# Realigned operands, padded bias rows and a reordered head in an eight-core LSTM kernel

## What was changed

- Two unused tiles go in: 896 bytes per partition ahead of `x_tile`, and 960 ahead of `m_hi`. Everything behind each of them moves.
- `bias_hi`, `bias_lo` and `pick` get 128 partitions in place of 4; VectorE first clears the two bias tiles, and GpSimd fills all of `pick`. The bias products thus run over 128 rows, of which 124 are zero.
- h(1) is turned by four transposes on TensorE (`turn_h(1)`, between x parts of gates I and F of step 2), not by blocks through memory.
- The head is put in another order: the products of x(1) for the first two chunks of gate C are grouped by kind, one blank product is moved behind the first bias product, the five blank products ahead of `x_part(0, I)` go, and ScalarE and VectorE take the splits, seeds and gates of the head in another order. The first h parts (t = 1) go by halves of the chunks.
- In step 1 ScalarE rounds h(1) ahead of the basis tables, and VectorE's low part of h(1) comes behind two column folds.

```diff
@@ -137,6 +137,7 @@
         y_offset = sb("y_offset", [P, T, 2])
 
         X_FIRST, X2_RING, Y_RING = 4, 3, 2
+        sb("fill_operands", [P, 224])
         x_tile = sb("x_tile", [P, X_FIRST, D])
 
         left_hi = [sb(f"left_hi{i}", [P, KC, P], F32R) for i in range(2)]
@@ -153,9 +154,9 @@
 
         with ExitStack() as loading:
             bias_row = sb("bias_row", [4, H], F32, loading)
-            bias_hi = sb("bias_hi", [4, H], F32R, loading)
-            bias_lo = sb("bias_lo", [4, H], F32R, loading)
-            pick = sb("pick", [4, 4, P], F32R, loading)
+            bias_hi = sb("bias_hi", [P, H], F32R, loading)
+            bias_lo = sb("bias_lo", [P, H], F32R, loading)
+            pick = sb("pick", [P, 4, P], F32R, loading)
         with ExitStack() as folding_rows:
             stage = [sb(f"stage{r}", [P, KC, 512], F32, folding_rows) for r in range(2)]
             real_sum = sb("real_sum", [P, D], F32, folding_rows)
@@ -181,6 +182,7 @@
         with ExitStack() as folding:
             f_hi = sb("f_hi", [P, KC, D], F32R, folding)
             f_raw, f_lo = raw_and_rounded("f_lo", [P, KC, D], folding)
+        sb("fill_matrix", [P, 240])
         m_hi = sb("m_hi", [P, KC, D], F32R)
         m_raw, m_lo = raw_and_rounded("m_lo", [P, KC, D])
 
@@ -215,7 +217,7 @@
         BLOCK = 32
         NB = P // BLOCK
         turned_by_dma = {("x", t) for t in range(3, T)}
-        turned_by_dma |= {("h", t) for t in range(1, T - 1)}
+        turned_by_dma |= {("h", t) for t in range(2, T - 1)}
         turned_by_dma |= {("x2", t) for t in range(T - 1)}
         tile_of = {"x": xn, "h": h_tile, "x2": x2}
 
@@ -251,6 +253,7 @@
 
         pick_filled = sem("pick_filled")
         pick_ready = sem("pick_ready")
+        bias_cleared = sem("bias_cleared")
         bias_hi_ready = sem("bias_hi_ready")
         bias_lo_ready = sem("bias_lo_ready")
         bias_spread = sem("bias_spread")
@@ -341,7 +344,7 @@
                 return list(zip((F, O), HALVES))
             return [(LATE_BANKS[max(0, t - (T - LATE))], slice(0, D))]
 
-        WARM_PRODUCTS = 6
+        WARM_PRODUCTS = 5
 
         G_ORDER = (2, 0, 1, 3)
 
@@ -418,8 +421,6 @@
             sp.dma_start(t_hi_raw[:], basis_hi).then_inc(basis_hi_loaded, 16)
             sp.dma_start(t_lo_raw[:], basis_lo).then_inc(basis_lo_loaded, 16)
             load_x(4)
-            write_blocks("h", 1)
-            read_blocks("h", 1)
             write_blocks("x", 3)
             read_blocks("x", 3)
             sp.wait_ge(edge_placed, 1)
@@ -541,8 +542,14 @@
                 c_products(0, 1)
                 pe.wait_ge(seeded[C], 1)
                 pe.wait_ge(x_hi_ready, 2)
-                c_products(1, 0)
-                c_products(1, 1)
+                bank = psum[:, bank_of(1, C), :]
+                for k in range(KC // 2):
+                    add_to(bank, left_hi[1][:, k, :], w_hi[C][:, k, :])
+                for k in range(KC // 2):
+                    add_to(bank, left_hi[1][:, k, :], w_lo[C][:, k, :])
+                pe.wait_ge(x_lo_ready, 2)
+                for k in range(KC // 2):
+                    add_to(bank, left_lo[1][:, k, :], w_hi[C][:, k, :])
                 spread_bias(I)
                 c_products(0, 2)
                 spread_bias(O)
@@ -556,13 +563,14 @@
                 load, bank = ("u", g), psum[:, g, :]
                 hi, lo = left_hi[0], left_lo[0]
                 pe.wait_ge(h_hi_ready, t)
-                for k in range(KC):
-                    if t == 1:
-                        wait_split_hi(load, k)
-                    add_to(bank, hi[:, k, :], u_hi[g][:, k, :])
-                pe.wait_ge(h_lo_ready, t)
-                for k in range(KC):
-                    add_to(bank, lo[:, k, :], u_hi[g][:, k, :])
+                for ks in (range(KC // 2), range(KC // 2, KC)) if t == 1 else [range(KC)]:
+                    for k in ks:
+                        if t == 1:
+                            wait_split_hi(load, k)
+                        add_to(bank, hi[:, k, :], u_hi[g][:, k, :])
+                    pe.wait_ge(h_lo_ready, t)
+                    for k in ks:
+                        add_to(bank, lo[:, k, :], u_hi[g][:, k, :])
                 for k in range(KC):
                     if t == 1:
                         wait_split(load, k)
@@ -633,10 +641,12 @@
                 pe.matmul(bank, row, bias_hi[:], start=True, stop=False)
                 pe.matmul(bank, row, bias_lo[:], start=False, stop=True).then_inc(bias_spread, 1)
 
-            def turn_h0():
-
-                pe.wait_ge(h_ready, 1)
-                pe.wait_ge(bias_ready, SPREAD_ORDER.index(F) + 1)
+            def turn_h(t):
+
+                pe.wait_ge(h_ready, t + 1)
+                if t == 0:
+                    pe.wait_ge(bias_ready, SPREAD_ORDER.index(F) + 1)
+                at_least(pe, h_lo_ready, t)
                 turn(H_BANK, h_tile, h_turned)
 
             def make_g():
@@ -665,17 +675,17 @@
             pe.wait_ge(bias_hi_ready, 1)
             pe.wait_ge(bias_lo_ready, 1)
             spread_bias(C)
+            fill(1, H_BANK)
             pe.wait_ge(ident_ready, 1)
             turn_first_x()
             fill(3, H_BANK)
             first_c_parts()
-            fill(5, X_BANK)
             x_part(0, I)
             x_part(1, I)
             x_part(0, O)
             turn_x(2)
             x_part(1, O)
-            turn_h0()
+            turn_h(0)
             x_part(1, F)
             for t in range(1, T):
                 for g in (C, I, F):
@@ -686,6 +696,8 @@
                 if t < T - 1:
                     x_part(t + 1, C)
                     x_part(t + 1, I)
+                    if t == 1:
+                        turn_h(1)
                     x_part(t + 1, F)
                     if t == 2:
                         make_m()
@@ -856,26 +868,27 @@
             act.wait_ge(minus_half_ready, 1)
             act.activation(warm[:], minus_half[:], ACT.Sigmoid).then_inc(warm_ready, 1)
             act.wait_ge(bias_loaded, 16)
-            act.copy(bias_hi[:], bias_row[:]).then_inc(bias_hi_ready, 1)
+            act.wait_ge(bias_cleared, 2)
+            act.copy(bias_hi[0:4], bias_row[:]).then_inc(bias_hi_ready, 1)
             keep_bias(C)
             first_x_hi()
             weight_hi(("w", C), 0)
             weight_hi(("w", C), 1)
             seed(1, C)
+            weight_hi(("w", C), 2)
             x_hi(1)
-            weight_hi(("w", C), 2)
             weight_hi(("w", C), 3)
             keep_bias(I)
-            weight_hi(("w", I), 0)
             keep_bias(O)
             seed(1, I)
+            weight_hi(("w", I), 0)
+            keep_bias(F)
             weight_hi(("w", I), 1)
-            keep_bias(F)
             gate(0, C)
+            weight_hi(("w", O), 0)
+            gate(0, I)
             seed(1, F)
             seed(1, O)
-            gate(0, I)
-            weight_hi(("w", O), 0)
             tanh_c(0)
             weight_hi(("w", O), 1)
             weights_hi(("w", F))
@@ -920,16 +933,16 @@
                 if t == 4:
                     x2_hi_part(3)
                 if t == 1:
+                    edge_row()
+                if t < T - 1:
+                    h_hi(t)
+                if t == 1:
+                    f_hi_part(0)
+                    f_hi_part(1)
                     act.wait_ge(basis_hi_loaded, 16)
                     act.copy(t_hi[:], t_hi_raw[:]).then_inc(t_hi_ready, 1)
                     act.wait_ge(basis_lo_loaded, 16)
                     act.copy(t_lo[:], t_lo_raw[:]).then_inc(t_lo_ready, 1)
-                if t < T - 1:
-                    h_hi(t)
-                if t == 1:
-                    edge_row()
-                    f_hi_part(0)
-                    f_hi_part(1)
                 if t == 2:
                     m_sin_part(0)
                     for n in range(KC):
@@ -1182,23 +1195,26 @@
                 dve.tensor_sub(m_lo[:, d, :], m_raw[:, d, :], m_hi[:, d, :].bitcast(F32)).then_inc(m_lo_ready, 1)
 
             dve.memset(blank_hi.bitcast(F32)[:], 0.0).then_inc(blank_ready, 1)
+            dve.memset(bias_hi.bitcast(F32)[:], 0.0).then_inc(bias_cleared, 1)
+            dve.memset(bias_lo.bitcast(F32)[:], 0.0).then_inc(bias_cleared, 1)
             x_stats(0)
             dve.wait_ge(bias_hi_ready, 1)
-            dve.tensor_sub(bias_lo[:], bias_row[:], bias_hi.bitcast(F32)[:]).then_inc(bias_lo_ready, 1)
+            dve.tensor_sub(bias_lo[0:4], bias_row[:], bias_hi.bitcast(F32)[0:4]).then_inc(bias_lo_ready, 1)
             x_norm(0)
             x_stats(1)
             x_lo(0)
+            weight_lo(("w", C), 0)
             x_norm(1)
-            weight_lo(("w", C), 0)
             weight_lo(("w", C), 1)
+            weight_lo(("w", C), 2)
             x_lo(1)
-            weight_lo(("w", C), 2)
             weight_lo(("w", C), 3)
             weights_lo(("w", I))
             x_stats(2)
+            weight_lo(("w", O), 0)
             cell_ic(0)
```

(4 more changed lines are left out.)

## The computation

```python
def step(carry, xp_t):                       # xp_t = layernorm(x)[t] @ w + bias
    h_prev, c_prev = carry
    g = xp_t + h_prev @ u
    gates = sigmoid(g[:, :3 * H]); c_cand = tanh(g[:, 3 * H:])
    ig, fg, og = gates[:, :H], gates[:, H:2 * H], gates[:, 2 * H:]
    c = fg * c_prev + ig * c_cand
    h = og * tanh(c)
    return (h, c), h                         # 8 steps from h = c = 0

x = x + layernorm(hs)
y = real(ifft(fft(layernorm(x)) @ w_complex)) + ffn_bias   # w_complex: sparse 512 x 512
x = x + layernorm(y)
```

## The kernel as it stood

| | us |
|---|---|
| time, median of 3 runs | 221.37 (221.25 to 221.97) |
| profiled execution, its own time | 221.88 |
| its span on the slowest core | 220.2 |
| TensorE matmuls busy | 212.7 (97%) |
| VectorE / ScalarE / GpSimd busy | 143.0 / 95.2 / 35.7 |
| chain that ended last: TensorE's share | 82% |

### Its profile

The page is one execution under the profiler, slowest core; times in us unless marked ns, Lnnn a source line. Parts: engine busy times, 40 slices in busy tenths (PEclk is TensorE's granted clock), DMA queues, the critical chain, the costliest instruction groups (busy, mean ns, idle before and its releaser), DMA issues.

```text
span 220.2 us, 2782 instructions; the slowest of 8 cores (218.8 to 220.2 us)
## 1 busy us (share of the span) xinstructions
PE 212.7 (97%) x957; PEld 172.5 (78%) x957; DVE 143.0 (65%) x299; ACT 95.2 (43%) x152; POOL 35.7 (16%) x56
## 2 busy tenths in 40 slices
PE   7999999999999999999999999999999999999990
PEld 5557888888789889888888888888888888888880
DVE  3636589999896593754793299716980387225964
ACT  3558669763574503434411453146311642236060
POOL 4100000314000040000050003300330014001283
PEclk9999999999999999999999999999999999999999
DMA  5999999943310033322234214350236002310024
GB/s 119 190 302 264 327 352 301 341 191 95 88 64 0 3 93 96 112 85 45 74 115 137 58 51 108 130 143 0 69 106 162 0 23 78 85 58 0 0 81 157
DMA packets 20536, 25.89 MB, mean 118 GB/s; under 512 B 2085, under 2 KB 11557, under 8 KB 20266
## 3 DMA queue, kind: packets, MB, share of 16 engines
q1 hardware_dynamic: 20226, 25.31, 38.6%
q10 hardware_dynamic: 296, 0.40, 0.5%
HBM read 18.89 MB, written 6.82 MB: 117 GB/s over the span
## 4 chain that ended last, share of the span: by engine, by line
PE 82%; DVE 6%; POOL 4%; DMA 3%; issue 2%; ACT 1%; SPq 1%; POOLq 0%; DVEq 0%
PE psum L497 71%; PE psum L622 2%; POOL y_late L1330 2%; PE psum L580 2%; PE psum L578 2%; PE psum L579 2%; DMA gate_c<-blocks_h 2%; DMA blocks_h<-gate_io 1%; PE psum L633 1%; SPq L383 1%; POOL y_rstd L1311 1%; PE psum L466 1%; DVE x_bn L957 1%; DVE h_tile L1042 1%; PE psum L634 1%
## 5 line engine op out<-in xcount | busy, mean ns | idle before, releaser
L1311 POOL TENSOR_TENSOR h_rstd<-h_ve,minus_half 128x1 f32<-128x1 f32 x8 | 5.3, 663 | 94.9 <-DVE h_ve L961 94.9
L1311 POOL TENSOR_TENSOR x_rstd<-x_ve,minus_half 128x1 f32<-128x1 f32 x16 | 13.6, 848 | 33.1 <-DVE x_ve L961 33.1
L1004 DVE TENSOR_TENSOR left_lo<-xn,left_hi 128x512 fp32r<-128x512 f32 x5 | 3.5, 690 | 22.6 <-ACT left_hi L747 22.6
L784 ACT COPY psum<-bias_all 128x512 f32<-128x512 f32 x28 | 16.5, 591 | 0.8
L497 PE MATMUL psum<-w_hi,left_hi 128*128 128x512 f32 x60 | 16.7, 395 | 0.0
L497 PE MATMUL psum<-w_hi,left_lo 128*128 128x512 f32 x60 | 16.5, 391 | 0.0
L497 PE MATMUL psum<-w_lo,left_hi 128*128 128x512 f32 x60 | 16.2, 392 | 0.0
L755 ACT CAST left_hi<-gate_c 128x512 fp32r<-128x512 f32 x6 | 3.7, 620 | 26.8 <-DMA gate_c<-blocks_h 26.8
L497 PE MATMUL psum<-u_hi,left_hi 128*128 128x512 f32 x56 | 15.1, 392 | 0.0
L497 PE MATMUL psum<-u_lo,left_hi 128*128 128x512 f32 x56 | 15.1, 392 | 0.0
L772 ACT ACTIVATE gate_c<-psum 128x512 f32<-128x512 f32 x8 | 4.8, 600 | 23.8 <-PE psum L497 23.8
(11 more groups left out here) (169 smaller groups left out, 507.6 us busy)
## 6 DMA issues: line engine op xcount, KB each, us to landing
w_lo_raw<-w SPq DMA_DIRECT2D x4, 512.0 KB, 14.3
u_lo_raw<-u SPq DMA_DIRECT2D x4, 512.0 KB, 15.1
stage<-spectrum SPq DMA_DIRECT2D x2, 1024.0 KB, 16.9
blocks_x<-xn SPq DMA_DIRECT2D x7, 256.0 KB, 2.0
x<-blocks_x SPq DMA_DIRECT2D x28, 64.0 KB, 2.5
blocks_h<-gate_io SPq DMA_DIRECT2D x6, 256.0 KB, 2.2
gate_c<-blocks_h SPq DMA_DIRECT2D x24, 64.0 KB, 2.2
blocks_x<-gate_f SPq DMA_DIRECT2D x5, 256.0 KB, 2.0
```

The costliest lines, as they stand in the source:

```text
L784: act.copy(psum[:, bank_of(t, g), :], bias_all[:, g, :]).then_inc(seeded[bank_of(t, g)], 1)
L1004: dve.tensor_sub(*lo_views(left_lo[side], left_hi[side], "x", t)).then_inc(x_lo_ready, 1)
L1311: pool.tensor_tensor(r[:, t, :], ve[:, t, :], minus_half[:], ALU.pow).then_inc(ready, 1)
```

## Timing with the edit

Run time stayed within half a per cent, down by 0.47%.

The changed kernel takes 220.42 us (median) where the kernel before takes 221.48: ratio 0.9953, 95% interval 0.9942 to 0.9963. That is about 1.06 us, or 0.5%, faster.

The account below looks back on a forecast made before the run. TensorE was taken to bound the kernel, time being products times spacing. The head's terms came to minus 1.6 us (219.8 without alignment) and alignment to minus 3.1, giving 216.5 us, range 209.5 to 220.5.

Parts of the forecast that it names:

- alignment at minus 3.1: Steady 512-column products: fillers move operands of some 780, giving back 4 ns of the 16 lost on each; the uncertain term.
- the head at minus 1.6: Start of TensorE's work: bias products minus 0.9, blank products minus 0.95, transposes plus 0.45, h(1) delay minus 0.2.
- That TensorE bounds the kernel: From 12 to 200 us: TensorE busy 97%, nothing waits inside its row, so time is products times spacing.
- The 128-row bias products: Bias products in the head: three pairs on 128 rows instead of 4 give back about 0.3 us each, minus 0.9.
- The five blank products: Ahead of gate I: removal gives minus 1.15 us, perhaps 0.2 lost again waiting for weights, so minus 0.95.
- plus 0.45 less 0.2 for the route through memory: Turning h(1) on TensorE: four added transposes cost 0.45 us; the DMA route's 0.2 us delay of h(1) goes.
- The other end of its scale: Alignment's best case on the steady products: all 16 ns of each given back, time 209 us.
- The way to slower: Gate I weights: alignment does nothing, TensorE idles and falls to half clock for some 16 products, 0.23 more each; 223.5 us.

## Review

### Why the prediction had the direction and missed the size

It forecast 216.5 us, 5 less than before; measured was 1.06 less. The range, 209.5 to 220.5, holds the 220.42 by 0.1 us, and only because it was wide. The two large terms of its sum each came out 1.3 to 2 us too high: alignment at minus 3.1 gave 1.2 to 1.4, and the head at minus 1.6 gave 0.3 on the slowest core and, measured without the fillers, a loss of 0.4.

**The main cause.** The gain is that of the operands' places, and nothing else in the change reaches the end. With the two fillers alone the kernel took 0.9937 of the time before (0.9915 to 0.9959), about 1.4 us less; with all the rest and no fillers it took 1.0020 (1.0005 to 1.0036). Steady products went from 228.9 to 226.7 ns (109.89 to 108.83 us for 480 of them), in both kernels with fillers and in neither without.

**That TensorE bounds the kernel, so that its products times their spacing is the time: held only from 57 us on, and not on every core.** On the slowest core it worked to 0.2 us: from the h part of gate C of step 2 to the end the span shortened from 162.6 to 161.4 us. Two other cores lost 0.7 and 1.6 us more behind it, to a wait for h(3), which still goes through memory. Ahead of that point a sum of TensorE's own work was the wrong sum. TensorE had been running with hardly any wait, but what feeds it was not far ahead, and the 97% busy on the page could not show how far. Before, on the slowest core, ScalarE began to round the first half of the weights u of gate O at 39.68 us for 1.05 us, and TensorE took them up at 43.65: they lay ready for 2.9 us. A head 3.65 us shorter uses that up. h(1) had no margin at all: it came back from memory at 56.93, and the products on it began at 57.60, 0.2 us later than the row of products ahead of them would have let them.

**The head's minus 1.6 us: too small in the head and nothing at the end. This is the first step that failed.** In the head the change gave more than was counted: the h part of gate C of step 1 began 3.65 us earlier on the slowest cores, 2.6 us in the mean of all eight. Of the 3.65, 1.9 had been won by the first bias product of gate I, in the reordered start, for which nothing was counted. The 128-row bias products were read rightly in kind and a little low (a round of two bias and three ordinary products went from 1.55 to 1.13 us, and the three rounds together gave 1.2 us, where 0.9 was counted). The five blank products gave their 1.15, and 0.6 was lost again to small gaps at the weights of gates I and O, where 0.2 was counted. Then 1.0 us went to a wait for the weights u of gate O, 1.55 us to a wait for h(1), about 0.45 to its transposes and the remaining 0.4 to smaller gaps, and 0.27 us was left at the h part of gate C of step 2. With the five blank products put back the kernel took 0.9958 of the time before (0.9937 to 0.9979), the same as without them, where the prediction counted 0.95 us for their removal.

**That the new order on ScalarE costs nothing: not looked at, and it is the larger new wait.** The edge row, a row of the FFT weights, was put ahead of the rounding of h(1). It waits for VectorE to fold the rows of those weights, so h(1), turned by TensorE at 50.3 us, lay until 56.7. With h(1) taken ahead of the edge row and its low part ahead of the column folds, the kernel took 0.9887 of the time before (0.9842 to 0.9932), some 1.5 us less than the changed kernel. The prediction priced the turning of h(1) on TensorE at plus 0.45 less 0.2 for the route through memory. The transposes cost that, but the route was worth more than the 0.2 us by which it delayed TensorE before: turned on TensorE, h(1) could be rounded at 50.5 us (with the edge row behind it) and not at 56.9. That a shorter head without the turning would have run into the route is an argument from these rows; no run tried it. In the changed kernel the queue of ScalarE gave all of it back. The diff showed it in a few moved lines.

**That late weights are the other half.** VectorE's work from the splitting of the last weights to the row folds is an unbroken queue of 14.7 us on the slowest core, so the weights' landing sets when h(1) is free. With u of gate F not loaded, and that part of the result left out, the kernel took 0.9855 of the time before (0.9821 to 0.9890), no core waited for weights of u, and the longest wait for h(1) fell from about 1.6 to 1.20 us, on three cores instead of six. From 12 to 40 us the transfers ran at 328 to 334 GB/s on core 0 of the changed kernel, whose weights came first, and at 314 to 316 on core 7, the latest, and the profile has the DMA engines of both busy 98% of the time or more. The Trainium skill, page "SBUF — State Buffer", section "A bandwidth-pool intuition that's wrong (but worth ruling out)", gives about 358 GB/s as what memory feeds one core and says that this, not SBUF, is nearly always the limit; the trace has rates a little below that figure, and whether memory is the limit here no run shows. With these engines busy throughout, nothing that TensorE does earlier brings the weights sooner. Which of the eight cores get theirs late differs from run to run, and the kernel's time is the latest one's; what decides that was not tried.

**Alignment at 4 ns for each of 780 products: right in kind, too high. This is the second step that failed.** It is 2.2 ns. On the last 600 or so, where nothing hides it, that is 1.2 us measured, not 3.1; ahead of them the waits swallow it. The 4 ns had no row behind it. The clue was that products on slices of the Fourier basis stand 0.24 us apart and not 0.23, but over the 16 of them that have 512 columns the mean is 232.6 ns, 4 above the steady products, and it stays there (232.8) behind the fillers. The other end of its scale is a slip besides: 16 ns on each of 780 products is 12.5 us, which gives 207.3 and not 209. The Trainium skill, page "TensorE: Matmul & The Clock Gate", section "Step-by-step: what each phase is for", puts the gap of 512-column products at 216 ns; the trace has 228.9 and 226.7, so alignment gives back 2 of the 13 ns above that figure, and what the other 11 are no run here shows. The Trainium skill, page "SBUF — State Buffer", section "Operand start alignment", speaks of which starts are legal and says that its runs timed nothing; the two runs with and without fillers add a time to it.

**The clock.** The way to slower, a fall of the clock in a gap where the blank products had been, did not come: the gap there was 0.33 us on the slowest core, and the granted clock is 1.00 in every stretch up to 207 us, at its 2.4 GHz level, across new idle times of 1.0 and 1.55 us.

### What to carry to other kernels

An engine that is busy 97% of the span may still be only a microsecond or two behind what feeds it: before a saving is added up, look for each operand at how long it had been ready, and let the saving go no further than the smallest of those margins on the slowest core, unless the operand itself comes earlier by the change. Here the margins were 2.9 us for the weights u of gate O and none for h(1). When a diff moves an operation in the queue of an engine that is mostly idle, ask what the moved operation waits for, since all behind it waits too. And a change of several parts is soon split: the fillers alone and all the rest without them were two runs, and they showed that two lines did the whole of it.

### What the runs showed of the hardware

- The place of an operand in SBUF changes TensorE's spacing: 228.9 ns for 512 columns with the operands at their former places, 226.7 with the fillers, the same in all profiled executions to within 0.2% (109.89 and 108.83 us for 480 products) and whatever the bias products do. Which operand, the streamed or the loaded one, and which of the two fillers does it was not tried.
- Products on 4 rows between products on 128 rows cost more than they look: a round of five took 1.55 us, and 1.13 us when all ran on 128 rows, 124 of them zero.
- Cores of one execution differ by 3.6 us in when they can begin to round the same weights (36.3 us on one, 39.9 on another in the changed kernel), at nearly the same granted clock, and the order of the cores is another in each run. From 12 to 40 us those two cores moved 331 and 315 GB/s.
